# A pipelined attention and expert-FFN kernel: masked scores ahead of the gated z, the bias part behind the b_low products, first mixing weights normalized in their copies, last regrouping over two queues

## The chip, the cores and the metric

The kernel runs on one core of a Trainium2 chip. The metric is the device time of one execution in microseconds (us). Engines are named as in the profile: PE is TensorE's matmuls and PEld its weight loads, DVE is VectorE, ACT is ScalarE, POOL is GpSimd, SP is SyncE, which only issues DMAs here. A name with a q (SPq, ACTq) is an engine's instruction queue issuing a transfer.

## The reference

The input x is (32, 64, 1024). A small network on cond_128 gives eight mixing weights per batch row (a softmax), which mix eight 64x64 matrices into one matrix per batch row:

```python
att = softmax(h @ W2 + b2)                           # (32, 8)
agg_w = einsum('bk,koi->boi', att, weight[..., 0])
y = einsum('boi,bih->boh', agg_w, x) + (att @ bias_k)[:, :, None]
Q, K, V = yh * q_bind, yh * k_bind, yh * v_bind      # yh: four heads of 256
attn = where(causal, sigmoid(4 * scale * einsum('bthd,bshd->bhts', Q, K)), 0)
x = x + einsum('bhts,bshd->bthd', attn, V)
c = conv1d(x, groups=4, taps=9) + ctx                # ctx: from cond_128
gate = softmax over the 16 best of 64 scores of c    # other experts 0
x = x + ((c @ A_w.T) * gate) @ B_w.T * 2
```

The FFN's gate spreads 64 numbers over 512 columns, eight to an expert.

## The kernel before, in words

Two batch rows of 64 tokens make a pair, a tile of 128 partitions; there are 16 pairs, and pair (i, j) is number 2i+j. Every engine runs the same list of steps, `step(a, c, f)`: pair a is in attention, pair c, one behind, in the convolution, pair f, two behind, in the FFN. The first four steps, which fill the pipeline, and the last two, which drain it, are written out; the others are a loop. Each engine's order is written by hand and engines meet at semaphores. This text calls step((1, 0), (0, 1), (0, 0)) step 3 and the one after it step 4.

In a step TensorE makes y (L1206, into the banks ps_y), z = c times A (L1335 to L1344; for pair 0 L1293), the scores (L1224), the convolution of the regrouped rows xg (L1267, eight groups), m, which is the masked scores attnT times the mixing weights (L1235), the transposes of the gated z (L1352), the attention product of m and x (L1250, into ps_y again) and the output product with B (L1391 to L1396; for pair 0 L1307 to L1317). Products of two float32 factors are made in up to three passes of rounded "hi" parts and "lo" remainders: lo is raw minus hi, one subtraction (x_lo, a_lo, b_lo, m_lo, c_lo, zt_lo). ScalarE rounds to hi, VectorE or GpSimd subtracts.

VectorE does in a step, in this order: `final` (L1060), `residual` (L1048: r_sb plus x, into x1), two `bias_mask` (L903, bm: mask times bias), `y_out` (L880), `router` (L914 to L936, ending with the gated z, zg, L945), `masked` (L958 attnT, L965 cprod, L974 cvec: sums that carry the bias through the attention), `conv_out` (L991), `m_low` (L1006), `zt_low`, `conv_out` again, `attn_out` (L1036: r_sb from ps_y, cvec and vb, for four heads) and `final`. cvec is needed by `attn_out`. In step 3 three of four pieces of a_lo (L863, two eighths each) stand ahead of the routing, and the four b_lo products (L868) stand around the heads of `attn_out`: two, heads 0 and 1, two, heads 2 and 3.

TensorE's y writes ps_y and so waits until `attn_out` has read it:

```python
wait(pe, r_rdy, (2 if is_third(pair) else n * 4 - 2) + 2 * j)
```

GpSimd makes kT (L517), x_lo (L542) and c_lo (L548). In step 3 it holds c_lo back until all four b_lo are there, and x_lo until cprod is:

```python
if is_first(f):
    pool.wait_ge(c_step, 5)
if a is not None and not is_first(a) and not is_second(a):
    x_low(a)
if is_first(f):
    pool.wait_ge(b_lo_rdy, PIECES)
if c is not None and not is_first(c):
    conv_low(c)
```

SP issues the regrouping, eight transfers from x1 to xg for a pair (L364); for the second pair ScalarE issues three of them (L672). Ahead of all this stands a start of small products. The mixing weights of pair 0 (wt_sb and wn_sb) are made on VectorE by `pair_weights`: the exponentials of the pair's rows, spread over the partitions by a matmul with half_mask (L1155), times the eight matrices (L836) and summed (L840), then copied into place (L843), one lower half on ScalarE (L602). cinv is the reciprocal of the exponentials' sum, spread by the same matmul.

## Time and profile before

| | before |
|---|---|
| median of 3 runs | 353.90 us (353.83 to 353.93) |
| the profiled execution | 353.48 us, span 351.6 us |
| PE busy | 345.4 us, 98% of the span |
| DVE busy | 229.7 us, 65% |
| POOL busy | 110.9 us, 32% |
| ACT busy | 84.4 us, 24% |
| granted TensorE clock (PEclk) | mean 1.000, a 9 (90% or more) in all 40 slices |
| chain that ended last | PE 90%, DVE 5%, SPq 1%, DMA 1%, issue 1%, ACT 1% |

The span runs from the first instruction to the last; the execution's own time has a little around it. A matmul counts as busy from its start to a modelled end, so matmuls in a stream overlap, and a row of many gives the length of the whole stream. One float32 matmul appears as two passes. Rows leave the numbers out of the program's names: x1_sb stands as x_sb, wk0 as wk (pair 2's x is loaded into wk0 once the weights are made). The chain that ended last is the profile's path back from the last instruction; its shares say which engine's work set the end.

### The profile page before, as it was taken

The page shows a single profiled execution, that of the slowest core. Times are in us where ns is not written, and L with a number is a line of the kernel's source. Part 1 is how long each engine was busy: PE and PEld are TensorE (multiplying, and loading weights), DVE is VectorE, ACT ScalarE, POOL GpSimd, SP SyncE. Part 2 cuts the span into 40 slices and gives each one's busy share as a digit, 9 for nine tenths or more (in the row PEclk, how much of TensorE's full clock was granted, in tenths as well). Part 3 has the DMA queues.
Part 4 walks back from the last instruction along what each step waited for, and adds up shares of the span by engine and source line. Part 5 has one row for each costly group of instructions (what it writes and reads, how often), then busy time and mean ns, then how long its engine had stood idle before and what let it go on. Part 6 is the DMA issues. An engine that isn't in the chain of part 4 may idle for free.

```text
span 351.6 us, 8063 instructions
## 1 busy us (share of the span) xinstructions
PE 345.4 (98%) x2811; PEld 320.4 (91%) x2811; DVE 229.7 (65%) x635; ACT 84.4 (24%) x169; POOL 110.9 (32%) x84
## 2 busy tenths in 40 slices
PE   7999999999999999999999999999999999999996
PEld 6789889999899999989899998989999898999895
DVE  5878997847565674756568475655847565583543
ACT  5325460402213040221304022130402213030210
POOL 4345027132242413224241322424132242411110
PEclk9999999999999999999999999999999999999999
DMA  6968545324242433414252251424225142502202
GB/s 222 363 181 251 115 152 118 87 82 88 95 77 86 103 82 88 107 58 84 79 111 78 85 111 60 82 74 111 83 86 110 55 87 76 106 5 80 42 30 91
DMA packets 41319, 35.87 MB, mean 102 GB/s; under 512 B 16400, under 2 KB 33368, under 8 KB 41304
## 3 DMA queue, kind: packets, MB, share of 16 engines
q1 hardware_dynamic: 38516, 29.82, 33.4%
q10 hardware_dynamic: 2788, 5.85, 5.0%
q8 instruction: 9, 0.15, 0.2%
q14 instruction: 6, 0.05, 0.1%
HBM read 17.65 MB, written 9.46 MB: 77 GB/s over the span
## 4 chain that ended last, share of the span: by engine, by line
PE 90%; DVE 5%; SPq 1%; DMA 1%; issue 1%; ACT 1%; POOL 0%; ACTq 0%; DVEq 0%; POOLq 0%
PE ps_c L1267 16%; PE ps_y L1206 8%; PE ps_z L1335 7%; PE ps_z L1392 7%; PE ps_z L1391 7%; PE ps_z L1396 7%; PE ps_z L1344 7%; PE ps_z L1336 7%; PE ps_y L1250 6%; PE ps_s L1224 4%; PE ps_s L1235 2%; PE ps_t L1352 2%; SPq L364 1%; DMA xg<-x_sb 1%; DVE a_lo L863 1%
## 5 line engine op out<-in xcount | busy, mean ns | idle before, releaser
L548 POOL TENSOR_TENSOR c_lo<-c_sb,c_hi 128x1024 fp32r<-128x1024 f32 x15 | 36.0, 2399 | 126.6 <-ACT c_hi L729 120.0
L1267 PE MATMUL ps_c<-toep_sb,xg 128*128 128x128 f32 x512 | 64.4, 278 | 0.4 <-DMA xg<-x_sb 0.4
L1267 PEld LDWEIGHTS ps_c<-toep_sb,xg 128*128 128x128 f32 x512 | 59.9, 191 | 1.7 <-DMA xg<-x_sb 0.5
L1335 PE MATMUL ps_z<-a_hi,c_hi 128*128 128x264 f32 x224 | 60.0, 300 | 0.0
L517 POOL TENSOR_TENSOR kT<-yT,qk 128x512 f32<-128x512 f32 (+1 forms) x32 | 32.2, 1027 | 79.0 <-DVE yT L880 79.0
L1336 PE MATMUL ps_z<-a_lo,c_hi 128*128 128x264 f32 x224 | 56.6, 283 | 0.0
L1060 DVE TENSOR_TENSOR o_sb<-ps_z,x_sb 128x512 f32<-128x512 f32 x30 | 20.7, 691 | 49.2 <-PE ps_z L1396 49.2
L1391 PE MATMUL ps_z<-b_hi,zt_hi 128*128 128x512 f32 x112 | 43.7, 390 | 0.0
L1392 PE MATMUL ps_z<-b_lo,zt_hi 128*128 128x512 f32 x112 | 43.7, 390 | 0.0
L1336 PEld LDWEIGHTS ps_z<-a_lo,c_hi 128*128 128x128 f32 x224 | 42.3, 189 | 0.0
L1335 PEld LDWEIGHTS ps_z<-a_hi,c_hi 128*128 128x128 f32 x224 | 42.2, 188 | 0.0
L680 ACT ACTIVATE q_sb<-ps_z 128x16 f32<-128x16 f32 x15 | 2.8, 184 | 124.1 <-PE ps_z L1344 120.2
L1344 PE MATMUL ps_z<-a_hi,c_lo 128*128 128x264 f32 x224 | 31.8, 284 | 0.0
L542 POOL TENSOR_TENSOR x_lo<-x_sb,x_hi 128x1024 fp32r<-128x1024 f32 x13 | 31.0, 2386 | 0.0
L1396 PE MATMUL ps_z<-b_hi,zt_lo 128*128 128x512 f32 x112 | 30.2, 390 | 0.0
L1036 DVE SCALAR_TENSOR_TENSOR r_sb<-ps_y,cvec,vb 128x256 f32<-128x256 f32 x64 | 26.7, 479 | 4.1 <-PE ps_y L1250 3.4
L1344 PEld LDWEIGHTS ps_z<-a_hi,c_lo 128*128 128x128 f32 x224 | 29.2, 188 | 0.0
L1206 PEld LDWEIGHTS ps_y<-wt_sb,x_sb 128*128 128x128 f32 x220 | 27.9, 199 | 1.5 <-issue 0.4
L914 DVE COPY rs<-ps_t 128x64 f32<-128x64 f32 x16 | 3.6, 225 | 38.5 <-PE ps_t L1283 38.4
L1206 PE MATMUL ps_y<-wt_sb,x_sb 128*128 128x128 f32 x220 | 28.2, 283 | 0.3 <-ACT wt_sb L602 0.3
L1396 PEld LDWEIGHTS ps_z<-b_hi,zt_lo 128*128 128x128 f32 x112 | 20.9, 188 | 4.3
L1391 PEld LDWEIGHTS ps_z<-b_hi,zt_hi 128*128 128x128 f32 x112 | 21.1, 188 | 3.8
(192 smaller groups left out, 570.1 us busy)
## 6 DMA issues: line engine op xcount, KB each, us to landing
out<-o_sb SPq DMA_DIRECT2D x31, 256.0 KB, 2.0
xg<-x_sb SPq DMA_DIRECT2D x121, 64.5 KB, 2.5
x_sb<-in_x SPq DMA_DIRECT2D x15, 512.0 KB, 3.5
a_raw<-in_a_t ACTq DMA_DIRECT2D x4, 528.0 KB, 6.4
b_raw<-in_b_t ACTq DMA_DIRECT2D x4, 512.0 KB, 6.1
bias_bc<-bias_d SPq DMA_DIRECT2D x31, 64.0 KB, 3.2
wk<-in_pair_w SPq DMA_DIRECT2D x2, 256.0 KB, 4.6
toep_sb<-in_toep ACTq DMA_DIRECT2D x1, 512.0 KB, 4.1
```

Of the source, the lines that this page charges most:

```text
L517: return nc.gpsimd.tensor_tensor(kT[:, tiles], yT[:, tiles], qk[:, tiles].unsqueeze(2).to_broadcast([P, count, P]), ALU.mult)
L542: nc.gpsimd.tensor_tensor(x_lo[par][:], x_of(pair)[:], x_hi[par][:].bitcast(F32), ALU.subtract).then_inc(xlo_rdy, 1)
L548: nc.gpsimd.tensor_tensor(c_lo[:], c_sb[:], c_hi[:].bitcast(F32), ALU.subtract).then_inc(clo_rdy, 1)
L1036: nc.vector.scalar_tensor_tensor(out=r_sb[:, h, :], in0=ps_y[h // 2][:, (h % 2) * HD:(h % 2 + 1) * HD], scalar=cvec[:, h:h + 1], in1=vb[:, ...
L1206: last = nc.tensor.matmul(out_k, x_of(pair)[:, h, half * P:(half + 1) * P], wt_sb[par][:], start=True, stop=True)
L1267: last = nc.tensor.matmul(ps_c[j][:, g * P:(g + 1) * P], xg[:, j, g, k:k + M], toep_sb[:, g, k, :], start=(k == 0), stop=(k == 1))
L1335: nc.tensor.matmul(bank, c_hi[:, q, :], a_hi[:, q, cols], start=(q == 0), stop=False)
L1336: nc.tensor.matmul(bank, c_hi[:, q, :], a_lo[:, q, cols], start=False, stop=False)
L1344: last = nc.tensor.matmul(bank, c_lo[:, q, :], a_hi[:, q, cols], start=False, stop=(q == Q - 1))
L1391: nc.tensor.matmul(ps_z[j][:], zt_hi[:, k, :], b_hi[:, k, cols], start=(k == 0), stop=False)
L1392: nc.tensor.matmul(ps_z[j][:], zt_hi[:, k, :], b_lo[:, k, cols], start=False, stop=False)
L1396: last = nc.tensor.matmul(ps_z[j][:], zt_lo[:, k, :], b_hi[:, k, cols], start=False, stop=(k == NT - 1))
```

## The change

It has six parts. (1) In step 3 VectorE makes attnT ahead of the two zg products. (2) The rest of `masked` for that pair, now `bias_part` (two bm, cprod, cvec), moves behind the b_lo products, which now all stand ahead of the heads; x_lo on GpSimd waits for attnT instead of cprod. (3) One of the two eighths of a_lo's second piece goes from VectorE to GpSimd. (4) The last pair's regrouping goes over two queues, five transfers on SP and three on ScalarE. (5) The first pair's m_lo is made in two pieces of two heads. (6) cinv comes from a matmul of half_mask with the rows' reciprocals (lgs) and a ScalarE copy, and the first mixing weights are scaled by it when they are copied, not in their product; the lower half of wn_sb is copied by ScalarE. Cut to its core:

```diff
@@ sp, regroup
-                    for g in range(1 if is_second(pair) and j else G):
+                    for g in range(1 if (is_second(pair) or is_last(pair)) and j else G):
@@ pool, step
-                    a_low(0)
+                    a_low(0, slice(0, 2))
                     bind_k((1, 0))
+                    a_low(1, slice(2, 3))
                 if is_first(f):
-                    pool.wait_ge(c_step, 5)
+                    pool.wait_ge(attn_rdy, 3)
@@ act, start
             act.wait_ge(cond_mm, 5)
+            nc.scalar.activation(cinv[:], ps_s[:, 0:1], ACT.Copy).then_inc(cinv_rdy, 1)
+            act.wait_ge(cond_mm, 6)
             nc.scalar.activation(att_t[:], ps_c[0][0:NK, 0:B], ACT.Copy).then_inc(att_t_rdy, 1)
...
+            act.wait_ge(cinv_rdy, 1)
+            nc.scalar.activation(wt_sb[0][S:P, S:P], wkc[S:P, 0], ACT.Copy,
+                                 scale=cinv[S:P]).then_inc(wt0_rdy, 1)
@@ act, step
-                if is_first(f):
+                if is_first(f) or is_last(c):
                     regroup_rest(c)
...
                     x_third_load()
+                    act.wait_ge(wkc_rdy, 2)
+                    nc.scalar.activation(wn_sb[0][S:P, S:P], wkc[S:P, 1], ACT.Copy,
+                                         scale=cinv[S:P]).then_inc(wn0_rdy, 1)
@@ dve, pair_weights
-                nc.vector.scalar_tensor_tensor(out=wk_prod[form], in0=wk0[:, form], scalar=cinv[:],
-                                               in1=ps_c[1][:, 0:NK].unsqueeze(1).to_broadcast([P, S, NK]),
-                                               op0=ALU.mult, op1=ALU.mult).then_inc(wk_step, 1)
+                nc.vector.tensor_tensor(wk_prod[form], wk0[:, form],
+                                        ps_c[1][:, 0:NK].unsqueeze(1).to_broadcast([P, S, NK]),
+                                        ALU.mult).then_inc(wk_step, 1)
...
-                for lo in ((0,), (0, S))[form]:
-                    nc.vector.tensor_copy(dst[0][lo:lo + S, lo:lo + S], wkc[lo:lo + S, form]).then_inc(done, 1)
+                dve.wait_ge(cinv_rdy, 1)
+                nc.vector.tensor_scalar(dst[0][0:S, 0:S], wkc[0:S, form], cinv[0:S], None, ALU.mult).then_inc(done, 1)
...
-            nc.vector.reciprocal(cinv[:], ps_c[1][:, NK:NK + 1]).then_inc(cinv_rdy, 1)
@@ dve, masked
-                if is_first(pair):
+                if not is_third(pair):
+                    bias_part(pair)
+
+            def bias_part(pair):
+                n = number(pair)
+                if is_first(pair) or is_third(pair):
                     bias_mask(pair, 0)
                     bias_mask(pair, 1)
                 wait(dve, bm_rdy, n * 2 + 2)
@@ dve, m_low
+                for heads in (((0, 2), (2, H)) if is_first(pair) else ((0, H),)):
...
+                                                ).then_inc(mlo_rdy if heads[1] == H else mlo_first, 1)
@@ dve, step
                 if f is not None:
                     router(f)
+                if is_first(f):
+                    masked(a)
+                if f is not None:
+                    gated(f)
...
                 if is_first(f):
-                    b_low(0)
-                    b_low(1)
+                    for i in range(PIECES):
+                        b_low(i)
+                    bias_part(a)
                 if is_first(a):
                     dve.wait_ge(vb_in, 16)
                 if a is not None:
-                    attn_out(a, range(2))
-                if is_first(f):
-                    b_low(2)
-                    b_low(3)
-                if a is not None:
-                    attn_out(a, range(2, H))
+                    attn_out(a, range(H))
@@ pe
-            nc.tensor.matmul(ps_c[1][:, 0:NK + 1], half_mask[:], expo[:],
+            nc.tensor.matmul(ps_c[1][:, 0:NK], half_mask[:], expo[:, 0:NK],
+                             start=True, stop=True).then_inc(cond_mm, 1)
+            pe.wait_ge(cond_dve, 4)
+            nc.tensor.matmul(ps_s[:, 0:1], half_mask[:], lgs[:, 2:3],
                              start=True, stop=True).then_inc(cond_mm, 1)
...
-                    if (h, i) == (0, 2):
+                    if (h, i) == (0, 2) and is_first(pair):
+                        pe.wait_ge(mlo_first, 2)
+                    if (h, i) == ((2, 2) if is_first(pair) else (0, 2)):
                         wait(pe, mlo_rdy, n * 2 + 2)
```

The program's order on VectorE in step 3, from the end of the routing to the first convolution output. Before:

```order
L936 TENSOR_SCALAR gate<-gate,gsum 128x64
L945 TENSOR_TENSOR zg<-ps_z,gate 128x248
L945 TENSOR_TENSOR zg<-ps_z,gate 128x264
L958 SCALAR_TENSOR_TENSOR attnT<-th,mask_st 128x256
L965 SCALAR_TENSOR_TENSOR cprod<-th,bm 128x256
L974 TENSOR_REDUCE cvec<-cprod 128x4
L991 TENSOR_TENSOR c_sb<-ps_c,bias_bc 128x8x64
```

and in the changed kernel:

```order
L943 TENSOR_SCALAR gate<-gate,gsum 128x64
L967 SCALAR_TENSOR_TENSOR attnT<-th,mask_st 128x256
L954 TENSOR_TENSOR zg<-ps_z,gate 128x248
L954 TENSOR_TENSOR zg<-ps_z,gate 128x264
L1005 TENSOR_TENSOR c_sb<-ps_c,bias_bc 128x8x64
```

attnT has moved ahead of both zg products, and cprod and cvec no longer stand here. Further on in the same step on VectorE, from the second convolution output to the residual. Before:

```order
L991 TENSOR_TENSOR c_sb<-ps_c,bias_bc 128x8x64
L868 TENSOR_TENSOR b_lo<-b_raw,b_hi 128x1024 x2
L1036 SCALAR_TENSOR_TENSOR r_sb<-ps_y,cvec,vb 128x256 x2
L868 TENSOR_TENSOR b_lo<-b_raw,b_hi 128x1024 x2
L1036 SCALAR_TENSOR_TENSOR r_sb<-ps_y,cvec,vb 128x256 x2
L1060 TENSOR_TENSOR o_sb<-ps_z,x_sb 128x512 x2
L1048 TENSOR_TENSOR x_sb<-r_sb,wk 128x4x128 x2
```

and in the changed kernel:

```order
L1005 TENSOR_TENSOR c_sb<-ps_c,bias_bc 128x8x64
L875 TENSOR_TENSOR b_lo<-b_raw,b_hi 128x1024 x4
L910 TENSOR_TENSOR bm<-mask_ts,bias_bc 64x64 x2
L979 SCALAR_TENSOR_TENSOR cprod<-th,bm 128x256
L988 TENSOR_REDUCE cvec<-cprod 128x4
L1053 SCALAR_TENSOR_TENSOR r_sb<-ps_y,cvec,vb 128x256 x4
L1077 TENSOR_TENSOR o_sb<-ps_z,x_sb 128x512 x2
L1065 TENSOR_TENSOR x_sb<-r_sb,wk 128x4x128 x2
```

All four b_lo and the whole bias part now stand between the convolution output and the first head. GpSimd's order at that place is x_lo, then c_lo, in both kernels. On ScalarE's queue near the end the changed kernel has:

```order
L686 ACTIVATE q_sb<-ps_z 128x16
L689 ACTIVATE qT_sb<-ps_t 16x128
L678 DMA xg<-x_sb 128x1x129 x3
L694 ACTIVATE rs<-rs 128x64
L717 ACTIVATE zt_hi<-ps_t 128x512
```

The three transfers, which SP issued before, stand between the query rows and the routing's exponential (rs).

## Rows read from the trace of the kernel before

**Rows 1.** Waits of PE: waiting line, line waited for, us in total, times, longest.

```profile
PE ps_c L1267 <- DMA xg<-x_sb: 0.4, 1, 0.4
...
PE ps_s L1235 <- DVE attnT L958: 0.2, 1, 0.2
```

**Rows 2.** Timeline, PE, first y: start, us, line, count, idle before and releaser.

```profile
9.59 2.90 PE L1206 MATMUL ps_y<-wt_sb,x_sb 128*128 128x128 f32 x12 [0.29 <-ACT wt_sb L602]
```

**Rows 3.** Timeline, DVE, 19 to 24 us.

```profile
19.47 1.66 DVE L1036 SCALAR_TENSOR_TENSOR r_sb<-ps_y,cvec,vb 128x256 f32<-128x256 f32 x4 [0.73 <-DMA vb<-vb_d]
...
22.69 1.39 DVE L880 TENSOR_TENSOR yT<-ps_z,bias_bc 128x512 f32<-128x512 f32 x2 [0.24 <-DMA bias_bc<-bias_d]
```

**Rows 4.** Timeline, SP's queue, 11 to 23 us.

```profile
11.38 0.34 SPq L389 DMA_DIRECT2D vb<-vb_d  x1
...
19.71 1.88 SPq L352 DMA_DIRECT2D bias_bc<-bias_d  x3
```

**Rows 5.** Timeline, POOL, 23 to 55 us.

```profile
23.53 2.04 POOL L517 TENSOR_TENSOR kT<-yT,qk 128x512 f32<-128x512 f32 x2 [4.15 <-DVE yT L880]
...
52.28 2.37 POOL L548 TENSOR_TENSOR c_lo<-c_sb,c_hi 128x1024 fp32r<-128x1024 f32 x1 [6.62 <-DVE b_lo L868]
```

**Rows 6.** Timeline, PE, step 3's m and step 4's y.

```profile
43.02 0.67 PE L1235 MATMUL ps_s<-attnT,wn_sb 128*128 128x256 f32 x2 [0.22 <-DVE attnT L958]
...
52.83 1.95 PE L1206 MATMUL ps_y<-wt_sb,x_sb 128*128 128x128 f32 x16
```

**Rows 7.** Timeline, DVE, step 3 from attnT to the heads.

```profile
42.46 0.41 DVE L958 SCALAR_TENSOR_TENSOR attnT<-th,mask_st 128x256 f32<-128x256 f32 x1
42.80 0.42 DVE L965 SCALAR_TENSOR_TENSOR cprod<-th,bm 128x256 f32<-128x256 f32 x1
43.25 0.42 DVE L974 TENSOR_REDUCE cvec<-cprod 128x4 f32<-128x256 f32 x1
...
46.80 2.35 DVE L868 TENSOR_TENSOR b_lo<-b_raw,b_hi 128x1024 fp32r<-128x1024 f32 x2
49.06 0.87 DVE L1036 SCALAR_TENSOR_TENSOR r_sb<-ps_y,cvec,vb 128x256 f32<-128x256 f32 x2
49.85 2.35 DVE L868 TENSOR_TENSOR b_lo<-b_raw,b_hi 128x1024 fp32r<-128x1024 f32 x2
52.12 0.87 DVE L1036 SCALAR_TENSOR_TENSOR r_sb<-ps_y,cvec,vb 128x256 f32<-128x256 f32 x2
```

**Rows 8.** Timeline, ACT, step 3 around m_hi.

```profile
41.98 2.01 ACT L638 ACTIVATE b_hi<-b_raw 128x1024 fp32r<-128x1024 f32 x2 [0.67 <-issue]
43.89 0.76 ACT L704 ACTIVATE m_hi<-ps_s 64x256 fp32r<-64x256 f32 x2
```

**Rows 9.** Timeline, DVE, four short windows: two bm, one bm, one residual, one compare.

```profile
38.34 0.46 DVE L903 TENSOR_TENSOR bm<-mask_ts,bias_bc 64x64 f32<-64x64 f32 x2
...
24.68 0.97 DVE L903 TENSOR_TENSOR bm<-mask_ts,bias_bc 64x64 f32<-64x64 f32 x1
...
54.10 1.11 DVE L1048 TENSOR_TENSOR x_sb<-r_sb,wk 128x512 f32<-128x512 f32 x1
...
60.85 0.68 DVE L927 TENSOR_TENSOR rs<-rs 128x64 f32<-128x64 f32 x1
```

**Rows 10.** Timelines of SP's and ACT's queues: the last regrouping, and three transfers from ACT.

```profile
322.16 5.05 SPq L364 DMA_DIRECT2D xg<-x_sb  x8
...
36.95 1.89 ACTq L672 DMA_DIRECT2D xg<-x_sb  x3
```

**Rows 11.** Timeline, PE, 329 to 337 us.

```profile
329.32 0.61 PE L1267 MATMUL ps_c<-toep_sb,xg 128*128 128x128 f32 x4
330.28 0.71 PE L1267 MATMUL ps_c<-toep_sb,xg 128*128 128x128 f32 x4 [0.36 <-DMA xg<-x_sb]
...
335.55 1.14 PE L1344 MATMUL ps_y<-a_hi,c_lo 128*128 128x264 f32 x8
```

**Rows 12.** Timeline, POOL, the last c_lo.

```profile
333.00 2.39 POOL L548 TENSOR_TENSOR c_lo<-c_sb,c_hi 128x1024 fp32r<-128x1024 f32 x1 [15.28 <-ACT c_hi L729]
```

More of the change, by code:

```diff
@@ L239, in adaln_attn_ffn_kernel @@
         mlo_rdy = sem("mlo_rdy")
+        mlo_first = sem("mlo_first")
         xhi_rdy = sem("xhi_rdy")
@@ L529, in bind_k, with a_low @@
                         bind(4 * j, 4).then_inc(k_rdy, 1)
-            def a_low(i):
-                qs = slice(i * Q // PIECES, (i + 1) * Q // PIECES)
+            def a_low(i, qs):
                 pool.wait_ge(a_hi_rdy, i + 1)
@@ L601, in _ @@
             act.wait_ge(wkc_rdy, 1)
-            nc.scalar.activation(wt_sb[0][S:P, S:P], wkc[S:P, 0], ACT.Copy).then_inc(wt0_rdy, 1)
+            act.wait_ge(cinv_rdy, 1)
+            nc.scalar.activation(wt_sb[0][S:P, S:P], wkc[S:P, 0], ACT.Copy,
+                                 scale=cinv[S:P]).then_inc(wt0_rdy, 1)
             act.wait_ge(bias0_mm, 1)
@@ L666, in regroup_rest @@
             def regroup_rest(pair):
-                act.wait_ge(x1_rdy, 4)
-                act.wait_ge(c_mm, 2)
+                n = number(pair)
+                act.wait_ge(x1_rdy, n * 2 + 2)
+                act.wait_ge(c_mm, n * 2)
                 for g in range(1, G):
@@ L841, in pair_weights @@
                 dve.wait_ge(wkc_rdy, form + 1)
[L842 to L843 removed]
+                dve.wait_ge(cinv_rdy, 1)
+                nc.vector.tensor_scalar(dst[0][0:S, 0:S], wkc[0:S, form], cinv[0:S], None, ALU.mult).then_inc(done, 1)
             dve.wait_ge(cond_mm, 4)
[L846 removed]
             dve.wait_ge(wk0_in[0], 16)
[L848 removed]
             pair_weights(0, wt_sb, wt0_rdy)
[L850 removed]
+            dve.wait_ge(cond_mm, 6)
             dve.wait_ge(const_step, 7)
@@ L860, in a_low @@
             def a_low(i):
-                qs = slice(i * Q // PIECES, (i + 1) * Q // PIECES)
+                qs = slice(i * Q // PIECES + (i == 1), (i + 1) * Q // PIECES)
                 dve.wait_ge(a_hi_rdy, i + 1)
@@ L937, in router, with gated @@
                                         ALU.mult, ALU.mult).then_inc(gate_rdy, 1)
+            def gated(f):
+                n = number(f)
                 wait(dve, gate_rdy, n + 1)
@@ L960, in masked @@
                                                op0=ALU.add, op1=ALU.mult).then_inc(attn_rdy, 1)
-                if is_first(pair):
+                if not is_third(pair):
+                    bias_part(pair)
+            def bias_part(pair):
+                n = number(pair)
+                if is_first(pair) or is_third(pair):
                     bias_mask(pair, 0)
@@ L1003, in m_low @@
                 wait(dve, ax_mm, n * 2)
-                for j in range(2):
-                    rows = slice(j * S, (j + 1) * S)
-                    nc.vector.tensor_tensor(m_lo[rows, :, rows], ps_s[rows, 0:H * S]
-                                            .rearrange("p (h t) -> p h t", h=H),
-                                            m_hi[rows, :, rows].bitcast(F32), ALU.subtract).then_inc(mlo_rdy, 1)
+                for heads in (((0, 2), (2, H)) if is_first(pair) else ((0, H),)):
+                    hs = slice(*heads)
+                    for j in range(2):
+                        rows = slice(j * S, (j + 1) * S)
+                        nc.vector.tensor_tensor(m_lo[rows, hs, rows], ps_s[rows, heads[0] * S:heads[1] * S]
+                                                .rearrange("p (h t) -> p h t", t=S),
+                                                m_hi[rows, hs, rows].bitcast(F32), ALU.subtract
+                                                ).then_inc(mlo_rdy if heads[1] == H else mlo_first, 1)
             def zt_low(pair):
@@ L1071, in step @@
                         a_low(i)
-                if a is not None and not is_first(a) and not is_second(a):
+                if a is not None and not is_first(a) and not is_second(a) and not is_third(a):
                     bias_mask(a, 0)
@@ L1084, in step @@
                     router(f)
+                if is_first(f):
+                    masked(a)
+                if f is not None:
+                    gated(f)
                 if is_last(f):
                     final((f[0], 0), 1)
-                if a is not None:
+                if a is not None and not is_first(f):
                     masked(a)
@@ L1108, in step @@
                 if a is not None:
-                    attn_out(a, range(2))
-                if is_first(f):
-                    b_low(2)
-                    b_low(3)
-                if a is not None:
-                    attn_out(a, range(2, H))
+                    attn_out(a, range(H))
                 if f is not None:
@@ L1410, in step @@
                     if is_second(f):
-                        pe.wait_ge(a_lo_pool, 1)
+                        pe.wait_ge(a_lo_pool, 2)
                         pe.wait_ge(a_lo_rdy, PIECES - 1)
```

2 lines of the change are left out of this document (removed).

## The prediction, made blind

> **What bounds the kernel now.** I read the busy shares first: TensorE works 98% of the span, so an edit counts only where TensorE itself comes earlier or later. Then the list of TensorE's waits: of the places that this change touches it names two, L1235 (the product that makes m) waiting for the masked scores attnT, and L1267 (the convolution) waiting for the last regrouped rows xg [rows 1]. Then the timelines of all engines in the first 60 us, where the pipeline of pairs fills, and after 320 us, where it drains. Between them the steps repeat with TensorE busy throughout, so what is lost or won at 53 us arrives at the end unchanged. Pairs are counted from 0; "step 3" has pair 2 in attention, pair 1 in the convolution and pair 0 in the FFN, "step 4" begins with y of pair 3.
>
> **The start: weights normalized in their copies, first m in pieces.** On VectorE a reciprocal leaves the chain to the first weights and a multiply loses its scalar; TensorE gets one more small matmul (half_mask by lgs), ScalarE a copy to cinv ahead of att_t and the lower half of the second weights. TensorE sat idle 0.29 us ahead of the first y [rows 2], which may shrink, and the first m_lo comes in four products instead of two, so that attn_x can go on sooner. But two landings stand behind this, and neither moves with it. The attention output L1036 began at 19.47 because vb landed then, 0.73 us of waiting [rows 3]; vb was sent at 11.38 [rows 4], by a path that the change leaves alone. And yT of pair 1 waited 0.24 us, until 22.69, for bias rows sent at 19.71 [rows 3, 4]; from that yT follow GpSimd's kT, ending at 25.57 [rows 5], and the second half of pair 1's scores. What TensorE wins before 19 us it waits away by 25. I take 0. Ends: -0.24 if the bias rows land earlier by all of that wait, +0.2 if the added matmul and copy delay the first y.
>
> **Step 3, masked scores ahead of gated z.** L1235 began at 43.02, just behind attnT (42.46, 0.41 long) [rows 6, 7]. In the new order attnT stands ahead of the two zg products, and one eighth of a_lo and the two bm products no longer stand ahead of the routing. The listed wait of 0.22 goes, and with the late restart that follows it some 0.4: TensorE would reach y of pair 3 at about 52.3 instead of 52.83 [rows 6]. I book nothing for it, because that y will wait for something else.
>
> **Step 3, the bias part behind b_low.** y of pair 3 writes the banks ps_y, so it waits until attention output has read them: heads 0 and 1 of pair 2 for its first half, 2 and 3 for its second. Before, these were done at 49.06+0.87 = 49.93 and 52.12+0.87 = 52.99 [rows 7], and y ran from 52.83 without a stop. The change puts all four b_lo products, then two bm, cprod and cvec, ahead of all four heads.
>
> When do the b_lo products start? At 46.80 they followed m_lo, which followed ScalarE's m_hi at 43.89; that stood behind two b_hi from 41.98 [rows 7, 8]. None of this is moved, so I keep 46.80. If ScalarE's queue moves with the earlier routing it is 0.4 sooner: one end of my range. Two b_lo take 2.35, and an instruction begins 0.08 ahead of the end of the one before (2.35 on from 49.85 is 52.20, and the heads began at 52.12); four end at 46.80+2x2.35-0.08 = 51.42. The bias part alone costs 0.46 for both bm [rows 9], 0.45 for cprod (42.80 to 43.25) and 0.45 for cvec until its reader may start [rows 7]. So bm from 51.33, cprod 51.82, cvec 52.28, heads 0 and 1 from 52.73 to 53.60, and y at 53.66, some 0.06 after its release: 0.83 later than before.
>
> That is if nothing else runs. But GpSimd's c_lo waits for the fourth b_lo, and began 0.08 after its end: 52.28, 2.37 long [rows 5, 7]. The rows show what that does. Two bm took 0.46 together at 38.34 with GpSimd idle; the one at 24.68 took 0.97 and ended at 25.65, 0.08 after GpSimd's kT. The residual add at 54.10 took 1.11, ending 0.55 after c_lo; the routing compare at 60.85 took 0.68, nearly all of it waiting [rows 5, 9]. A VectorE product of two SBUF tiles stands still until the GpSimd product ends. Before, c_lo ran beside work on PSUM (heads, final) and only the residual add met it. Now c_lo runs from 51.50 to 53.87. The first bm slips through (51.33); the second comes at 51.57 and ends at 53.95. Then cprod from 53.98, cvec 54.43, heads 0 and 1 from 54.88 to 55.75, y at 55.80. Heads 2 and 3 follow at 56.54, in time for y's second half. **y of pair 3 is 2.97 us later**, and everything behind it.
>
> One link has no row: should the second bm win that race of 0.07 us, c_lo goes from about 51.87 to 54.24, and what counts is whether cprod, a fused multiply of two SBUF tiles, is held too. By the rows it may pass (y at 53.7) or be held (y at 56.0). The Trainium skill (SBUF — State Buffer, section Who interferes with whom) says that a VectorE instruction with two SBUF inputs and a GpSimd instruction that reads SBUF exclude each other, the first one keeping the port to its end; by that rule cprod is held, and y comes at 56.0.
>
> Late next are final of pair 0, the residual of pair 2 and its xg rows, by about 3 us like TensorE; there is no further loss.
>
> **The end: last regrouping over two queues.** SP issued eight xg transfers from 322.16, 0.64 apart; the last landed so late that the final convolution group began at 330.28, where the group before it (329.32, four passes of 0.11) would have let it begin at 329.77 [rows 10, 11]. Now SP's last is its fifth, 3x0.64 = 1.9 us sooner, and ScalarE's queue issues three, 0.63 each as at 36.95 [rows 10], from its copies of the query rows on. All land in time, which returns 0.51. Behind it c_lo of the last pair, done at 335.39, gated the passes that began at 335.55 [rows 11, 12], and it moves up by only about 0.4, since zt_lo stands ahead of its conv_out on VectorE. I take -0.45; ends -0.5 and 0, the latter if the exponential behind the three issues is late enough to delay the gate.
>
> **Sum.** 0 + 2.97 - 0.45 = +2.5 on the profiled execution's 353.48: 356.0. The median of the runs, 353.90, is 0.42 above that execution, so I expect 356.4 there. Own range of this case: 355.7 (b_lo 0.4 sooner, bias rows 0.24 sooner) to 357.1 (no gain at the end, second bm first).
>
> **Rivals.**
> 1. The hold does not happen, because bm and cprod pass ahead of c_lo or are not stopped: y is 0.83 late, the end returns 0.45, +0.4, 354.3. Against it: three rows of three different lines were held. For it: c_lo is ahead of the second bm by 0.07 us alone, and cprod has no row. Chance 0.10.
> 2. Faster: the small-products stretch is not what y waits for. cprod and cvec (0.90) and two bm (0.46) no longer stand ahead of m_lo; if ScalarE delivered m_hi 1.1 us sooner, b_lo would start at 45.7 and, unheld, the heads would free ps_y by 52.5, so that y comes 0.3 sooner and the end returns 0.45: -0.75, 353.1. It decides at the start of m_lo: 43.6 instead of 44.7. Against it: two b_hi stand ahead of m_hi [rows 8], and the hold. Chance 0.06.
> 3. The hold happens and TensorE's clock falls in it. The engine stands idle from about 52.5 to 55.8. The first y, after an idle start, ran 12 passes in 2.90 us, 0.24 each, against 16 in 1.95, 0.12 each, here [rows 2, 6]: the lower of the two levels, though the page grants full clock there too. If y of pair 3 ran so, 16 passes would take 1.9 more: 358.3. Chance 0.20. The Trainium skill (TensorE: Matmul & The Clock Gate, Part 1) says that this clock falls to half after idling and returns only after sustained work; no row of this trace has such a gap in mid-kernel.
>
> **The numbers.** The forecast has 0.60; 0.04 is left for sums between rivals 1 and the forecast. Forecast and rival 3 make 0.80: range 355.7 to 358.3. Against 353.9 a difference under 0.2%, 0.7 us, cannot be told from none. Slower 0.82 (forecast, rival 3, a part of the rest), same 0.12 (rival 1 and the other part), faster 0.06.
>
> **What would show it.** Right: in step 3 of the changed profile attnT ahead of zg and no TensorE wait at m; the second bm held to GpSimd's end, 2 us or more; TensorE idle some 3.5 us ahead of y of pair 3, named as a wait for r_sb; the last xg wait gone. Wrong: bm of 0.2 us each with c_lo running (rival 1); y at 52.5 or before (rival 2); y's sixteen passes taking 3 us or more, or a granted clock under 1.00 near 56 us (rival 3); or a shift already at 26 us, which would undo my zero for the start.

## The result, and the profile after

| | before | after |
|---|---|---|
| median | 353.87 us (353.77 to 353.93, 4 runs) | 359.04 us (356.18 to 360.65, 4 runs) |
| ratio | | 1.014, 95% interval 1.0091 to 1.0189 |
| profiled execution | 353.48 us, span 351.6 | 358.67 us, span 356.6 |
| mean granted TensorE clock of the runs | 1.0 | 0.99, 0.99, 0.995, 1.0 |

The change makes the kernel 1.4% slower. I had said 356.4, with a range from 355.7 to 358.3. The one execution at clock 1.0 took 356.18, the three at a lower clock 358.67 to 360.65. In the changed kernel the lines are L967 attnT, L954 zg, L875 b_lo, L910 bm, L979 cprod, L988 cvec, L1053 heads, L548 c_lo, L1226 y, L1255 m, L1289 the convolution, L1366 the last pass of z. First the waits of TensorE (waiting line, line waited for, us in total, times, longest):

```profile
PE ps_y L1226 <- DVE r_sb L1053: 3.4, 1, 3.4
```

The waits that [rows 1] named at m and at the last regrouped rows are no longer listed; one of 3.4 us stands in their place. The timeline of VectorE in step 3 (start, length, line, operation, out<-in, count, idle before and its releaser):

```profile
41.33 0.42 DVE L967 SCALAR_TENSOR_TENSOR attnT<-th,mask_st 128x256 f32<-128x256 f32 x1
41.67 0.75 DVE L954 TENSOR_TENSOR zg<-ps_z,gate 128x248 f32<-128x248 f32 x2
...
46.62 4.62 DVE L875 TENSOR_TENSOR b_lo<-b_raw,b_hi 128x1024 fp32r<-128x1024 f32 x4
51.16 2.61 DVE L910 TENSOR_TENSOR bm<-mask_ts,bias_bc 64x64 f32<-64x64 f32 x2
53.80 0.43 DVE L979 SCALAR_TENSOR_TENSOR cprod<-th,bm 128x256 f32<-128x256 f32 x1
54.26 0.42 DVE L988 TENSOR_REDUCE cvec<-cprod 128x4 f32<-128x256 f32 x1
54.72 1.66 DVE L1053 SCALAR_TENSOR_TENSOR r_sb<-ps_y,cvec,vb 128x256 f32<-128x256 f32 x4
```

The timeline of GpSimd in the same stretch:

```profile
51.32 2.37 POOL L548 TENSOR_TENSOR c_lo<-c_sb,c_hi 128x1024 fp32r<-128x1024 f32 x1 [7.10 <-DVE b_lo L875]
```

And that of TensorE:

```profile
42.69 0.60 PE L1255 MATMUL ps_s<-attnT,wn_sb 128*128 128x256 f32 x2
...
50.41 1.98 PE L1339 MATMUL ps_z<-b_lo,zt_hi 128*128 128x512 f32 x8
55.74 3.76 PE L1226 MATMUL ps_y<-wt_sb,x_sb 128*128 128x128 f32 x16 [3.35 <-DVE r_sb L1053]
```

Two bm of 0.46 [rows 9] take 2.61 together: the second ends at 53.77, 0.08 after c_lo. (It is 0.18 sooner than the 53.95 of the prediction because b_lo began at 46.62 and not at 46.80.) Behind it cprod, cvec and two heads pass, and y of pair 3 starts at 55.74 instead of 52.83 [rows 6]. Its sixteen passes take 3.76 instead of 1.95. Why, the table of stretches tells (length, PE busy with its instructions, granted clock, share of the DMA engines, GB/s):

```profile
core 0: us, PE busy (x), PEclk, DMA share, GB/s
51.00:54.40 3.40, 1.39 (x7) 1.00 0.00 0
54.50:61.30 6.80, 5.56 (x26) 0.50 0.31 95
61.30:63.00 1.70, 1.70 (x16) 1.00 0.81 144
```

TensorE stood idle from about 52.4, its clock fell to the lower of the two levels (1.2 of 2.4 GHz) at 54.5, ahead of y, and was back at 61.3. Not only y ran at it, but all 5.56 us of work in that stretch.

At the start VectorE's yT waited 0.95 us for the bias rows, not 0.24, and began 0.29 later than in [rows 3], although the attention output ahead of it (L1053) came 0.43 sooner:

```profile
19.04 1.66 DVE L1053 SCALAR_TENSOR_TENSOR r_sb<-ps_y,cvec,vb 128x256 f32<-128x256 f32 x4
...
22.98 1.30 DVE L887 TENSOR_TENSOR yT<-ps_z,bias_bc 128x512 f32<-128x512 f32 x2 [0.95 <-DMA bias_bc<-bias_d]
```

By the scores of step 3 little of this is left: they began at 39.72, against 39.67 before.

At the end the last convolution, whose rows the last regrouping brings, runs without the wait of [rows 11]; the timeline of TensorE there:

```profile
334.80 1.06 PE L1289 MATMUL ps_c<-toep_sb,xg 128*128 128x128 f32 x8
...
340.54 1.23 PE L1366 MATMUL ps_y<-a_hi,c_lo 128*128 128x264 f32 x8
```

### The profile page after: what moved, and what is told of

It is laid out like the page before. It is cut to its first block, busy times and chain, and to the rows that moved or that the text cites. A ratio compares the mean times of both kernels' runs of the same rounds, so it can differ in the third digit from the quotient of the medians.

```text
span 356.6 us, 8056 instructions
## 1 busy us (share of the span) xinstructions
PE 347.7 (97%) x2813; PEld 323.1 (91%) x2813; DVE 230.7 (65%) x635; ACT 85.0 (24%) x171; POOL 112.3 (31%) x85
## 4 chain that ended last, share of the span: by engine, by line
PE 94%; DVE 3%; issue 1%; ACT 1%; ACTq 0%; POOL 0%; DVEq 0%; POOLq 0%
PE ps_c L1289 16%; PE ps_y L1226 8%; PE ps_z L1357 8%; PE ps_z L1358 8%; PE ps_z L1366 8%; PE ps_z L1414 7%; PE ps_z L1413 7%; PE ps_z L1418 7%; PE ps_y L1272 6%; PE ps_s L1244 5%; PE ps_z L1315 2%; PE ps_s L1255 2%; PE ps_t L1374 2%; DVE b_lo L875 1%; PE ps_z L1226 1%
## 5 line engine op out<-in xcount | busy, mean ns | idle before, releaser
L548 POOL TENSOR_TENSOR c_lo<-c_sb,c_hi 128x1024 fp32r<-128x1024 f32 x15 | 36.0, 2401 | 128.2 <-ACT c_hi L735 121.1
L1289 PE MATMUL ps_c<-toep_sb,xg 128*128 128x128 f32 x512 | 63.9, 278 | 0.0
L1357 PE MATMUL ps_z<-a_hi,c_hi 128*128 128x264 f32 x224 | 60.9, 303 | 0.0
L1289 PEld LDWEIGHTS ps_c<-toep_sb,xg 128*128 128x128 f32 x512 | 59.7, 191 | 1.1
L1358 PE MATMUL ps_z<-a_lo,c_hi 128*128 128x264 f32 x224 | 57.4, 285 | 0.0
L1226 PEld LDWEIGHTS ps_y<-wt_sb,x_sb 128*128 128x128 f32 x220 | 29.4, 209 | 4.8 <-issue 3.7
L1226 PE MATMUL ps_y<-wt_sb,x_sb 128*128 128x128 f32 x220 | 30.0, 295 | 3.4 <-DVE r_sb L1053 3.4
L1366 PE MATMUL ps_z<-a_hi,c_lo 128*128 128x264 f32 x224 | 31.8, 284 | 0.0
L1366 PEld LDWEIGHTS ps_z<-a_hi,c_lo 128*128 128x128 f32 x224 | 29.2, 188 | 0.0
L1053 DVE SCALAR_TENSOR_TENSOR r_sb<-ps_y,cvec,vb 128x256 f32<-128x256 f32 x64 | 26.6, 479 | 3.5 <-PE ps_y L1272 3.4
```

Of the source, the lines that this page charges most:

```text
L548: nc.gpsimd.tensor_tensor(c_lo[:], c_sb[:], c_hi[:].bitcast(F32), ALU.subtract).then_inc(clo_rdy, 1)
L1053: nc.vector.scalar_tensor_tensor(out=r_sb[:, h, :], in0=ps_y[h // 2][:, (h % 2) * HD:(h % 2 + 1) * HD], scalar=cvec[:, h:h + 1], in1=vb[:, ...
L1226: last = nc.tensor.matmul(out_k, x_of(pair)[:, h, half * P:(half + 1) * P], wt_sb[par][:], start=True, stop=True)
L1289: last = nc.tensor.matmul(ps_c[j][:, g * P:(g + 1) * P], xg[:, j, g, k:k + M], toep_sb[:, g, k, :], start=(k == 0), stop=(k == 1))
L1357: nc.tensor.matmul(bank, c_hi[:, q, :], a_hi[:, q, cols], start=(q == 0), stop=False)
L1358: nc.tensor.matmul(bank, c_hi[:, q, :], a_lo[:, q, cols], start=False, stop=False)
```

## The experiments

Each kernel was timed beside the kernel before, on one chip per group; the kernel before had medians from 353.51 to 353.76 in the timed groups. "Clock 0.995" is the mean granted clock of an execution.

**First group: which part, and which mechanism.** The change again:

> The changed kernel again, for a second profile and more times. Theory: runs with granted clock 1.000 near 356.2, all others above it in the order of the time that the clock is low, up to about 3.4 us of low clock per loss of 1.7; y of pair 3 at 55.6 to 55.9 in any case.

357.75 (357.13 to 359.14, 5 runs), ratio 1.011 (1.0094 to 1.0125); clock 1.0 in two of the five, 357.13 and 357.54, and 0.995 in three. In the profiled one TensorE waited 3.45 us ahead of y, as in the change's first profile, but the stretch at half clock was half as long (the columns as above):

```profile
57.00:60.40 3.40, 3.05 (x14) 0.50 0.28 102
```

Two of the expected figures were missed. The executions at clock 1.0 are 0.9 to 1.3 above 356.2, and y of pair 3 began at 57.35, not at 55.6 to 55.9, since the scores of step 3 began 1.5 later than in the change's first profile. From those scores to y it is 16.12, against 16.02.

The change with c_lo held back until cvec is done:

```diff
-                    pool.wait_ge(b_lo_rdy, PIECES)
+                    pool.wait_ge(c_step, 6)
```

> The changed kernel, with GpSimd's c_lo held back until cvec of pair 2 instead of until the fourth b_lo, so that it no longer runs beside bm and cprod. Theory (the hold makes the long stall, and TensorE's clock falls in it): the two bm take 0.46 together, y of pair 3 starts near 53.6 instead of 55.7, TensorE idles about 1 us there, the granted clock stays 1.00, 354.0 to 354.6, all runs within 0.5. Rival (the bias part's place alone, whatever GpSimd does, makes the stall): y still at 55 or later, 356 to 361 with the same spread.

354.19 (353.94 to 354.86, 11 runs), ratio 1.0017 (1.0008 to 1.0027), clock 0.999 to 1.0. Moving one wait of GpSimd takes away 3.6 of the 4.1 us. The time and the clock are as expected; TensorE waited 1.44 us and not 1, y began at 54.53 and not near 53.6 (the scores came 0.74 later than before), and the runs spread over 0.9 and not 0.5. On VectorE the two bm are 0.46 again, with c_lo behind them:

```profile
52.09 0.47 DVE L910 TENSOR_TENSOR bm<-mask_ts,bias_bc 64x64 f32<-64x64 f32 x2
...
53.50 1.66 DVE L1053 SCALAR_TENSOR_TENSOR r_sb<-ps_y,cvec,vb 128x256 f32<-128x256 f32 x4
```

What stays, 0.57, is about the part's own length (0.83 in the prediction; from scores to y its profile has 0.96 to 1.05 more than before) less the gain at the end. The change without its second part:

```diff
-                    pool.wait_ge(attn_rdy, 3)
+                    pool.wait_ge(c_step, 5)
...
-                if not is_third(pair):
-                    bias_part(pair)
+                bias_part(pair)
...
-                    for i in range(PIECES):
-                        b_low(i)
-                    bias_part(a)
+                    b_low(0)
+                    b_low(1)
```

> The changed kernel with the bias part of pair 2 back in its old place (bm ahead of the routing, cprod and cvec behind attnT, b_lo and heads by turns, x_lo behind cprod); the other five parts stay. Theory: no stall ahead of y of pair 3, clock 1.00, the gain of the last regrouping stays: 353.2 to 353.6. Rival (another part of the change, the start or the ScalarE copies, carries some of the loss): over 354.2.

353.54 (11 runs), ratio 0.9999 (0.999 to 1.0008), in the expected range. Without the second part nothing is left of the loss. But the 0.45 that the end should give does not show in the median; the second group seeks it. The change with matmuls of ones in TensorE's gap:

```diff
+                if is_second(f):
+                    keep_busy(14)
                 if a is not None and not is_second(a) and not is_third(a):
                     y_product(a)
```

> The changed kernel with fourteen extra 128x128 products of ones (used by nothing) on TensorE ahead of y of pair 3, some 3.1 us, so that it works while VectorE is held. Theory (run-to-run spread and everything above 356.2 are the clock): y starts at 55.7 as before, its sixteen passes take 1.95, clock 1.00, 355.9 to 356.6 and all runs within 0.5. Rival (the spread has another source, such as landings or GpSimd): 356 to 361 again.

357.32 (356.78 to 358.65, 5 runs), ratio 1.0111 (1.0094 to 1.0129): missed, 0.7 above my upper figure, and the five spread over 1.9 us although their clock was 1.0. So the clock is not all of the spread, and not all that lies above 356.2. The clock itself did what I said: 1.0 in all five, and y at its full speed from nearly the same start as in the change:

```profile
52.56 3.29 PE L1150 MATMUL ps_t<-ones 128*128 128x128 f32 x28
55.82 2.02 PE L1226 MATMUL ps_y<-wt_sb,x_sb 128*128 128x128 f32 x16
```

In this profile TensorE then waited 0.83 us for the last regrouped rows, which took the gain at the end back.

**Second group: the parts alone, and the part moved the other way.** The kernel before with the second part alone:

> The kernel before with the second part alone (bias part behind all four b_low, x_lo behind attnT); the other parts undone. Theory (the hold by c_lo alone makes the loss): y of pair 3 starts at 55.7 to 55.9 instead of 52.83, and the run is 3.0 slower than before in executions without a fall of TensorE's clock, up to 5 slower with one. Rival (the loss needs the other parts too, such as the masked scores placed first): under 2 slower.

358.76 (357.98 to 359.67, 4 runs), ratio 1.013 (1.0113 to 1.0147), clock 0.99 to 0.995 in all four. y of pair 3 began at 55.94, from scores 0.26 later than before. The highest is 5.9 over the kernel before, where I had said up to 5. The other parts are not needed for the loss. The last regrouping alone:

```diff
-                    for g in range(1 if is_second(pair) and j else G):
+                    for g in range(1 if (is_second(pair) or is_last(pair)) and j else G):
...
-                if is_first(f):
+                if is_first(f) or is_last(c):
                     regroup_rest(c)
```

> The kernel before with the last regrouping over two queues alone. Theory: the eight groups of the last convolution run without a wait; 0.36 to 0.5 faster than before. Rival (the last regrouping gives nothing, which would be why the change without its bias part was not faster than before): within 0.15 of before.

353.68 (11 runs), ratio 0.9995 (0.9986 to 1.0004). In the profile the eight groups run without a wait, as expected. The median is 0.08 faster, as the rival has it, but the interval (0.5 faster to 0.14 slower) holds the theory's 0.36 to 0.5 too. The start's edits alone:

> The kernel before with the edits to the start alone (first m in pieces, first mixing weights normalized in their copies). Theory: the start's gain of 0.1 to 0.3 ends at the waits for the v and bias rows to land, so within 0.2 of before. Rival (the start's edits cost what the end gains, which would be why the change without its bias part was not faster than before): 0.3 to 0.6 slower.

353.70 (12 runs), ratio 1.0001 (0.999 to 1.0012): worth nothing alone, to 0.4 either way. Then the bias part ahead of b_low instead of behind it:

```diff
                 if f is not None:
                     gated(f)
+                if is_first(f):
+                    bias_part(a)
...
                     for i in range(PIECES):
                         b_low(i)
-                    bias_part(a)
```

> The change with its bias part moved the other way: the bias products ahead of the routing again, the part's product and sum right behind the gated z of step 3, x_lo behind the product; four b_low and then the heads. Theory: nothing on VectorE between b_low and the heads meets c_lo, y of pair 3 starts at 52.3 to 52.6 and the last regrouping's gain stays: 0.5 to 1.0 faster than before. Rival (three-operand operations that read PSUM, the heads, are held by c_lo as well): y of pair 3 at 53.5 or later, and slower than before.

353.10 (352.38 to 355.71, 11 runs), ratio 0.9984 (0.9968 to 1.0000): 0.66 faster by the median, at the edge of the noise. One of the eleven, the 355.71, had clock 0.995; it was not profiled, and why its clock fell is open. The start of y was missed in absolute time, 52.93, since the scores of step 3 came 0.54 later in that execution; from those scores it is 12.72, against 13.16 before.

**Third group: what is held, and for how long.** c_lo in pieces:

```diff
+                for q in range(0, Q, 2 if is_second(pair) else Q):
+                    part = slice(q, q + (2 if is_second(pair) else Q))
-                nc.gpsimd.tensor_tensor(c_lo[:], c_sb[:], c_hi[:].bitcast(F32),
+                    last = nc.gpsimd.tensor_tensor(c_lo[:, part], c_sb[:, part], c_hi[:, part].bitcast(F32),
```

> The change with GpSimd's c_lo of step 3 in four pieces of 256 columns instead of one of 1024. Theory (the second bias product waits for the end of the one GpSimd instruction that runs, and no longer): it is held for one piece, 0.6, and the products behind it for a piece more at most; y of pair 3 starts at 53.7 to 54.8 instead of 55.7, and without a fall of TensorE's clock the run is 0.4 to 1.6 slower than before. Rival (the product is held until GpSimd is idle, however its work is cut): y of pair 3 at 55.7 to 56.0, as in the change.

355.94 (355.03 to 357.91, 6 runs), ratio 1.0068 (1.0043 to 1.0094). The three runs at clock 1.0 took 355.03 to 355.33, 1.5 to 1.8 over before; three had 0.995. The full-clock loss reaches just over the expected 0.4 to 1.6. y of pair 3 began at 55.67, not at 53.7 to 54.8, from scores 1.13 later than before; from those scores it is 14.87, between the 13.16 of before and the 16.02 of the change. VectorE:

```profile
52.29 0.98 DVE L913 TENSOR_TENSOR bm<-mask_ts,bias_bc 64x64 f32<-64x64 f32 x2
53.31 0.85 DVE L982 SCALAR_TENSOR_TENSOR cprod<-th,bm 128x256 f32<-128x256 f32 x1
```

and GpSimd:

```profile
52.46 2.98 POOL L550 TENSOR_TENSOR c_lo<-c_sb,c_hi 128x256 fp32r<-128x256 f32 x4 [7.16 <-DVE b_lo L878]
```

The two bm take 0.52 more than unheld, cprod 0.43 more, each less than a piece: a held product waits for one instruction of GpSimd, not until that engine is idle. The four pieces take 2.98 where the one took 2.37. In the trace the pieces take 0.74, 0.73, 0.91 and 0.72 us: the fourth, beside which VectorE makes only cvec and the heads, is still longer than a quarter of 2.37, so most of the excess is a cost of each piece, and the third, beside which cprod ran, took some 0.18 more. The bias products in another form:

```diff
+                    nc.vector.scalar_tensor_tensor(out=bm[rows], in0=mask_ts[rows], scalar=1.0,
+                                                   in1=bias_bc[par][rows, j, 0, :],
+                                                   op0=ALU.mult, op1=ALU.mult).then_inc(bm_rdy, 1)
```

> The change with the two bias products of step 3 written as three-operand instructions (mask times 1 times bias), both inputs still in SBUF. Theory (what counts is that both inputs lie in SBUF, not the form): the second product is held to the end of c_lo as before, y of pair 3 starts at 55.7 to 55.9. Rival (only the two-operand form is held): y of pair 3 at 53.6 to 54.0, and the run within 0.5 of before.

358.31 (4 runs), ratio 1.0138 (1.0121 to 1.0154), clock 0.995 in all four. The form does not matter; the second one was held to 0.08 after c_lo, as in the change. (y began at 56.47, above the expected 55.7 to 55.9, from scores 0.58 later than before; from those scores it is 16.22.)

```profile
51.90 2.60 DVE L911 SCALAR_TENSOR_TENSOR bm<-mask_ts,bias_bc 64x64 f32<-64x64 f32 x2
```

The second part alone, with the gap filled as above:

> The kernel before with the second part alone, as in the earlier run of it, and 14 matmuls of 128x128 ones ahead of y of pair 3, their result unused. Theory (the part costs 3.0 by the hold and the rest of its loss is TensorE's clock): clock 1.0 in every execution, 2.8 to 3.3 slower than before, 1.3 to 2.3 faster than the same kernel without the fill. Rival (the excess of the filled change on the chip of the first runs, 0.7 over the hold and the end's gain, comes from the fill or from something else behind the hold): 3.6 to 4.2 slower than before.

357.43 (4 runs), ratio 1.0109 (1.0094 to 1.0123), clock 1.0 in all: 1.3 faster than unfilled (1.1 when each is taken against the kernel before on its own chip), at the lower end of what I expected or just under it. But it is 3.9 slower than before, not 2.8 to 3.3: that is the rival's range, so something besides hold and clock costs time in the filled kernels.

**Fourth group: second profiles.** The two filled kernels were 0.9 to 1.2 over the sum of hold and end, so four kernels were profiled once more. (The change's first profile started the scores of step 3 at 39.72; the 39.82 in the second expectation is a slip.)

> The kernel before, unchanged, for a second profile of it. Theory A (the landings of the loads at the start differ from execution to execution): the scores of step 3 start anywhere from 39.6 to 41.3, other than at 39.67, and the run's time moves with them. Theory B (they belong to the kernel): within 0.2 of 39.67.

> The change, unchanged, for a third profile of it (the first two started the scores of step 3 at 39.82 and 41.23). Theory A: anywhere from 39.6 to 41.3. Theory B cannot hold both already, so this look shows only how wide the scatter is. Either way y of pair 3 follows the scores by 15.9 to 16.2, and the last regrouping's groups land without a wait of TensorE over 0.3.

> The change with the gap filled, for a second profile. In the first, one group of the last regrouping took 4.4 from its issue to its landing and TensorE waited 0.83 for it. Theory A (run by run): no such landing this time, 8.8 to 8.9 from the last convolution's start to the last z's low part, and a time of 356.3 to 356.6 if the start is as early as then. Theory B (the fill or the kernel makes it late): the late landing is there again, 9.6 to 10.0.

> The bias part alone with the gap filled, for a second profile. In the first, the fourth group of the last regrouping landed 4.1 after its issue, and the scores of step 3 started at 40.82. Theory A: other values in both, the time following them. Theory B: both again within 0.2.

The table puts all profiled executions side by side: the start of the scores of step 3, the time from there to y of pair 3 (L1206 of before), the time from that y to the passes of the last z that read c_lo (L1344 of before, at 335.55), all in us from the timelines, and the length of the stretch at half clock, from the granted clock.

| execution | time | scores | to y | y to last z | half clock |
|---|---|---|---|---|---|
| before | 353.48 | 39.67 | 13.16 | 282.72 | 0 |
| before, second profile | 353.90 | 40.15 | 13.07 | 282.85 | 0 |
| change | 358.67 | 39.72 | 16.02 | 284.80 | 6.83 |
| change, second | 359.14 | 41.23 | 16.12 | 283.74 | 3.41 |
| change, third | 358.75 | 40.50 | 16.25 | 283.83 | 3.41 |
| change, c_lo behind cvec | 354.86 | 40.41 | 14.12 | 282.26 | 0 |
| change, c_lo in pieces | 357.50 | 40.80 | 14.87 | 283.77 | 3.41 |
| change, bm in the other form | 358.51 | 40.25 | 16.22 | 283.85 | 3.41 |
| change without second part | 353.18 | 39.66 | 13.12 | 282.22 | 0 |
| change, gap filled | 357.29 | 39.67 | 16.15 | 283.38 | 0 |
| the same, second | 357.18 | 39.44 | 16.24 | 283.43 | 0 |
| second part alone | 359.67 | 39.93 | 16.01 | 285.86 | 6.83 |
| second part alone, filled | 357.91 | 40.82 | 16.13 | 283.01 | 0 |
| the same, second | 356.91 | 39.93 | 16.02 | 282.92 | 0 |
| two queues alone | 353.88 | 40.34 | 13.04 | 282.42 | 0 |
| start alone | 353.33 | 39.84 | 13.04 | 282.64 | 0 |
| bias part early | 353.32 | 40.21 | 12.72 | 282.27 | 0 |
| the same, second | 352.73 | 39.74 | 12.61 | 282.23 | 0 |
| bias part early, old start | 352.50 | 39.68 | 12.53 | 282.21 | 0 |

The scores scatter by 1.8 us with no order by kernel; the change alone has 39.72, 40.50 and 41.23, so theory A holds there, and for before too (40.15, not within 0.2 of 39.67, with a time 0.42 longer). In the change's third profile y followed the scores by 16.25, just over the expected 15.9 to 16.2. Behind the scatter stand landings at the start, where the profiles name a cause: those of vb and the bias rows, and in six profiles a wait of 0.2 to 0.6 us for the second pair's xg rows near 27 us. In the change's second profile vb let VectorE go only at 20.72 instead of 19.47 [rows 3]:

```profile
20.72 1.66 DVE L1053 SCALAR_TENSOR_TENSOR r_sb<-ps_y,cvec,vb 128x256 f32<-128x256 f32 x4 [1.85 <-DMA vb<-vb_d]
```

The last stretch does belong to the kernel, as theory B of the filled change has it: both its profiles have 283.4 with a wait for the last regrouping (0.83 and 0.46), where the unfilled versions with two queues and full clock have 282.2 to 282.4. From the last convolution's start to that z it is 9.95 and 9.58, as in theory B (the second just under its 9.6). Not just one transfer was late there but four, at 4.05 to 4.45 us from issue to landing in the first profile and 3.71 to 4.10 in the second. In the filled second part the fourth was late again (3.73, after 4.10), though TensorE waited less for it, and scores and time moved, as theory A has it.

The DMA records show what these late transfers have in common. In every profile a 16 KB packet of a queue that the profile calls `instruction` (q8) runs for about 1 us near the last regrouping. Transfers that land before it, or as it begins, take 2.4 to 3.1 us. Of those still on their way most are late, up to 4.45. In the 15 unfilled profiles the packet starts 5.5 to 6.2 us after the regrouping's first issue: with one queue it meets the eighth transfer alone (3.63 us in before, against 2.38 to 2.55 for the other seven), for which TensorE waits in [rows 11], and with two queues all eight are down before it or within 0.3 us of its start. In the four filled profiles it starts 3.4 to 4.2 us after the first issue and meets several. So the filled kernels pay at the end for a moved packet, by the timing; no run moves the packet alone, so this is not shown to be the cause.

**Fifth group: the best version.** The early bias part with and without the new start, side by side. Without it the difference from before is the masked scores and the bias part ahead of b_low, and the last regrouping:

```diff
+                if is_first(f):
+                    masked(a)
+                if f is not None:
+                    gated(f)
+                if is_first(f):
+                    bias_part(a)
```

> The version with the bias part early and the start of the kernel before: masked scores ahead of the gated z, bias part right behind it, four b_low and then the heads, last regrouping over two queues; the weights and the first m as before the change. Theory (the start's edits are worth nothing, since the landings of the loads set the scores of step 3): within 0.3 of the version with the new start, and 0.5 to 1.0 faster than before. Rival (the new start gives part of that version's gain): 0.3 to 0.6 slower than it.

> The version with the bias part early and the new start, beside the one above on one chip. Theory: 0.5 to 1.0 faster than before, as in its first run (0.66), in executions at full clock.

Old start: 352.83 (352.50 to 353.67, 12 runs), ratio 0.9979 (0.9970 to 0.9988). New start: 353.04 (12 runs), ratio 0.9984 (0.9973 to 0.9996). Before: 353.51. So 0.68 and 0.47 faster (the second just under the expected 0.5 to 1.0), and the start is worth nothing here either. All 24 executions had clock 0.999 or 1.0. TensorE and VectorE in the old-start version:

```profile
50.40 1.98 PE L1326 MATMUL ps_z<-b_lo,zt_hi 128*128 128x512 f32 x8
52.21 1.96 PE L1215 MATMUL ps_y<-wt_sb,x_sb 128*128 128x128 f32 x16
```

```profile
42.31 0.41 DVE L973 SCALAR_TENSOR_TENSOR cprod<-th,bm 128x256 f32<-128x256 f32 x1
42.76 0.42 DVE L982 TENSOR_REDUCE cvec<-cprod 128x4 f32<-128x256 f32 x1
...
46.59 4.62 DVE L869 TENSOR_TENSOR b_lo<-b_raw,b_hi 128x1024 fp32r<-128x1024 f32 x4
51.13 1.65 DVE L1044 SCALAR_TENSOR_TENSOR r_sb<-ps_y,cvec,vb 128x256 f32<-128x256 f32 x4
```

y follows the output product without a gap, 0.62 sooner than before [rows 6], from scores at the same time (39.68 and 39.67).

## Why the prediction missed, step by step

- **The hold, +2.97: right.** I had the second bm ending at 53.95 and y at 55.80; it was 53.77 and 55.74. From scores to y it is 16.02 to 16.25 in the three profiles of the change, against 13.07 and 13.16 before: 2.9 to 3.2. Holding c_lo back took 3.6 of 4.1 us of loss away, and cutting it into pieces took 1.2 to 1.4 off the time from scores to y. The race for the second bm went as I had it. The link that had no row is settled by c_lo in pieces: cprod, a fused multiply of two SBUF tiles, is held too (0.85 instead of 0.42). The Trainium skill (SBUF — State Buffer, section Who interferes with whom) has the two sides exclude each other whenever VectorE has two SBUF inputs and GpSimd reads SBUF; the two bm in the three-operand form, 2.60 as against 2.61, agree with it.
- **TensorE's clock: this step failed.** The sum has no term for it, as if TensorE came out of a gap of 3.3 us at full speed; the fall stood only in rival 3, with too small a chance and too small a price. I gave it 0.20, because no row of before had such a gap. Gaps of 3.0 to 3.6 us, where they were profiled, went with a mean clock of 0.995 or less in 15 of 18 executions (7 of 10 of the change, all 4 of the second part alone, all 4 with the other form of bm). The price of 1.9 counted only the sixteen passes of y, and for these it was right (3.76 instead of 1.95). But all that TensorE does until the clock is back runs at half clock: against the 282.2 to 282.4 of unfilled versions with two queues and full clock, y to the last z is 1.3 to 1.6 longer with 3.41 us at half clock and 2.4 to 2.6 longer with 6.83; in the second part alone, against the 282.6 to 282.9 of one queue, 6.83 us cost 3.0 to 3.2. That is about half of the time that TensorE worked in the stretch (5.56 us in the change). Of the +5.2 of the change's profiled execution, 2.9 are the hold and some 2.5 the clock, and some 0.3 come off at the end. The Trainium skill (TensorE: Matmul & The Clock Gate, Part 1) has the clock halve after idling: the gap of 3.4 and the row at 0.50 agree, and the fills show the converse, clock 1.0 in all 11 executions. By these runs this case should have been the likeliest, at some 358 to 359.
- **The start, 0: right on average.** Alone it measured 1.0001, and with the early bias part the old start was no slower than the new. I did not foresee the scatter: the scores of step 3 move by up to 1.8 us from one execution to the next, at least in part with the landings at the start.
- **Masked scores first: right.** The wait at m is gone. The 0.4 that I booked nowhere is real once y waits for nothing else: with the bias part early it is 12.53 to 12.72 from scores to y in three profiles, instead of 13.07 and 13.16.
- **The end, -0.45: the wait went, but the term was too large.** I read the gain where the passes of z that read c_lo begin: there it is 282.2 to 282.4 instead of 282.6 to 282.9. But with two queues these passes run into c_lo, which moved up by less: their row is 1.23 to 1.25 us long instead of 1.13 to 1.14, and behind their start the executions take 18.05 to 18.19 instead of 17.81 to 17.93. From the start of the last convolution to the end of the execution it is 26.9 to 27.0 in the 11 unfilled profiles with two queues and 27.1 to 27.35 in the four with one: about 0.25 arrives. Alone it did not show in a median (0.9995, 0.9986 to 1.0004): it is smaller than the scatter of the start.
- **Open:** executions of the change at full clock on the first group's chip, 357.13 and 357.54, lie 1.0 to 1.4 above hold and end together (353.62 + 2.5), while the one beside the first result, 356.18, lies 0.2 below (353.87 + 2.5). The second part alone with its gap filled is 0.8 to 1.3 above 353.57 + 3.0; in its highest execution, the profiled one, the scores came 1.15 later than in before's first profile. Late landings at the start would do it in the others too; those executions were not profiled.

## What to carry to other kernels

Before moving a VectorE product of two SBUF tiles, look at which GpSimd product will run beside it: a 0.2 us product stood here for nearly the whole 2.4 us of the other, and the remedy is order (the small products earlier, or GpSimd's later), not another form. A gap of 3 us on a TensorE that was never idle cost here, in 15 of 18 executions, the gap and then about half of what it did until its clock was back: price the work of that whole stretch. And a gain of a few tenths that a median can't show can still be read from the interval between two instructions behind the scatter, if the interval goes to the end: read to the first passes of z, the last regrouping gave nearly 0.5, and read to the end of the execution about 0.25.

## What the runs showed of the hardware

- Three-operand heads that read PSUM and one SBUF tile ran beside c_lo unhindered (1.65 for four from 51.13, as 1.66 without it), while the same form with two SBUF inputs was held.
- The clock fell with a shorter gap too: 2.20 us of waiting ahead of y with c_lo in pieces, and 3 of 6 executions at 0.995. In that profile the clock fell 1.3 us after y had begun again, in the change's first profile 1.3 us ahead of y. With 1.4 us (c_lo behind cvec) none of 11 was under 0.999. The fall is not the same each time: the change's low stretches were 6.83, 3.41 and 3.41 us long.
- The 512 KB of vb and the first of the bias rows sent behind it on SP landed at 18.8 to 20.7 and 22.5 to 24.2 us in these profiles, with no order by kernel.
